# Attention and FFN on one core: values matmuls in pairs of key tiles, maxima transposed in one piece

## The edit

The values matmuls of key tiles 0 and 1 run together in a unit's fourth block, counted as above, those of key tiles 2 and 3 in the second block of the next round, right ahead of the probability sums; the other two blocks have none. There are four probability buffers, one for each key tile. The maxima are kept as (head, tile) columns, so that one transpose gives a 16 x 128 tile, where four gave 4 x 512; the two copies of it and the source of its DMAs have that shape. The attention copy runs in the second block, behind the last exponential, and the load of x_v stays where it was.

```diff
-LAG_PV = 9
+LAG_PV = (11, 13)
+LAG_V = 6
-        probs = sb("probs", [P, RING, GH, SEQ])
+        probs = sb("probs", [P, T, GH, SEQ])
-        neg_hi = sb("neg_hi", [GH, SEQ], F32R)
-        neg_lo = sb("neg_lo", [GH, SEQ], F32R)
+        neg_hi = sb("neg_hi", [GH * T, P], F32R)
+        neg_lo = sb("neg_lo", [GH * T, P], F32R)
-        row_neg = sb("row_neg", [P, NG, T, GH])
+        row_neg = sb("row_neg", [P, NG, GH, T])
...
-                wait(sp, pv_done, (b.u(g) - 1) * T)
+                wait(sp, pv_done, (b.u(g) - 1) * 2)
...
-                for t in range(T):
-                    last = nc.tensor.transpose(ps_m[0:GH, 0, t * P:(t + 1) * P], row_neg[:, g, t, :], ident[:])
-                last.then_inc(negt_ready, 1)
+                nc.tensor.transpose(ps_m[0:GH * T, 0, 0:P], row_neg[:, g, :, :].rearrange("p j t -> p (j t)"),
+                                    ident[:]).then_inc(negt_ready, 1)
...
-            def values(s, i):
-                b, v = at(s, i, LAG_PV), (i - LAG_PV) % BLOCKS
+            def values(s, i, pair):
+                b = at(s, i, LAG_PV[pair])
                 if not b:
                     return
-                g, k = v // 4, v % 4
-                here = (2 * b.r + g) * 4 + k
-                pe.wait_ge(exp_done, b.u(g) * (GH * T) + (k + 1) * GH)
-                if k == 0:
+                g = (i - LAG_PV[pair]) % BLOCKS // 4
+                pe.wait_ge(exp_done, b.u(g) * (GH * T) + (2 * pair + 2) * GH)
+                if pair == 0:
                     pe.wait_ge(xv_loaded[g], b.n * 16 + 16)
                     wait(pe, attn_copied, b.u(g))
-                for j in range(GH):
-                    h = g * GH + j
-                    last = mm(ps_pv[BLK * j:BLK * (j + 1), 0, :], x_v[:, k, h * DH:(h + 1) * DH],
-                              probs[:, here % RING, j, :], start=(k == 0), stop=(k == T - 1))
+                for k in (2 * pair, 2 * pair + 1):
+                    for j in range(GH):
+                        h = g * GH + j
+                        last = mm(ps_pv[BLK * j:BLK * (j + 1), 0, :], x_v[:, k, h * DH:(h + 1) * DH],
+                                  probs[:, k, j, :], start=(k == 0), stop=(k == T - 1))
                 last.then_inc(pv_done, 1)
...
-                    values(s, i)
+                    if i % 4 == 3:
+                        values(s, i, 0)
                     if i % 4 == 1:
+                        values(s, i, 1)
                         prob_sums(s, i)
...
-                    wait(act, pv_done, u * T + k - 2)
+                    wait(act, pv_done, (u - 1) * 2 + k // 2 + 1)
                 if j % 2 == 0:
-                    wait(act, add_done, u * (2 * (T - 1)) + (2 * k - 2 * (T - 1) if k < 3 else 0) + j // 2 + 1)
-                nc.scalar.activation(probs[:, here % RING, j, :], ps_st[:, j % 2, :], ACT.Exp).then_inc(exp_done, 1)
+                    wait(act, add_done, (u - 1) * (2 * (T - 1)) + 2 * (max(k, 1) - 1) + j // 2 + 1)
+                nc.scalar.activation(probs[:, k, j, :], ps_st[:, j % 2, :], ACT.Exp).then_inc(exp_done, 1)
...
-                    if i % 4 == 0:
+                    exps(s, i, 3)
+                    if i % 4 == 1:
                         copy_attention(s, i)
-                    exps(s, i, 3)
...
-                    v.tensor_reduce(row_neg[:, g, q, j:j + 1], ps_s[:, q % 2, :], AX.X, ALU.max,
+                    v.tensor_reduce(row_neg[:, g, j, q:q + 1], ps_s[:, q % 2, :], AX.X, ALU.max,
```

More of the change, by code:

```diff
@@ L150, in build @@
         mid_sb = small("mid_sb", [BLK, H, DH + 1])
-        assert at_byte <= RING * GH * tile_bytes
+        assert at_byte <= T * GH * tile_bytes
         k_stack = sb("k_stack", [P, RING * GH, SEQ], F32R)
@@ L359, in blocks @@
                             spread_c(b, i // 4)
-                        if b := at(s, i, LAG_PV - 3):
-                            load_v(b, (i - LAG_PV + 3) % BLOCKS // 4)
+                        if b := at(s, i, LAG_V):
+                            load_v(b, (i - LAG_V) % BLOCKS // 4)
                         if i == 6:
@@ L411, in add_tiles @@
                     wait(pool, sum_ready, u)
-                    nc.gpsimd.tensor_tensor(total, probs[:, (here - 1) % RING, heads, :], probs[:, here % RING, heads, :],
+                    nc.gpsimd.tensor_tensor(total, probs[:, 0, heads, :], probs[:, 1, heads, :],
                                             ALU.add).then_inc(add_done, 1)
@@ L415, in add_tiles @@
                     pool.wait_ge(add_done, u * (2 * (T - 1)) + 2 * (k - 2) + pair + 1)
-                    nc.gpsimd.tensor_tensor(total, total, probs[:, here % RING, heads, :],
+                    nc.gpsimd.tensor_tensor(total, total, probs[:, k, heads, :],
                                             ALU.add).then_inc(add_done, 1)
@@ L806, in high_neg @@
                     act.wait_ge(negt_ready, b.u((i - LAG_NEG) % BLOCKS // 4) + 1)
-                    nc.scalar.copy(neg_hi[:], ps_m[0:GH, 0, :]).then_inc(neghi_done, 1)
+                    nc.scalar.copy(neg_hi[:], ps_m[0:GH * T, 0, 0:P]).then_inc(neghi_done, 1)
             def exps(s, i, j):
@@ L814, in exps @@
                 u = b.u(g)
-                here = (2 * b.r + g) * 4 + k
                 act.wait_ge(st_ready, u * (GH * T) + k * GH + j + 1)
                 if j == 0:
-                    wait(act, pv_done, u * T + k - 2)
+                    wait(act, pv_done, (u - 1) * 2 + k // 2 + 1)
                 if j % 2 == 0:
-                    wait(act, add_done, u * (2 * (T - 1)) + (2 * k - 2 * (T - 1) if k < 3 else 0) + j // 2 + 1)
-                nc.scalar.activation(probs[:, here % RING, j, :], ps_st[:, j % 2, :], ACT.Exp).then_inc(exp_done, 1)
+                    wait(act, add_done, (u - 1) * (2 * (T - 1)) + 2 * (max(k, 1) - 1) + j // 2 + 1)
+                nc.scalar.activation(probs[:, k, j, :], ps_st[:, j % 2, :], ACT.Exp).then_inc(exp_done, 1)
             def copy_attention(s, i):
-                if b := at(s, i, LAG_PV + 3):
-                    g = (i - LAG_PV - 3) % BLOCKS // 4
-                    act.wait_ge(pv_done, b.u(g) * T + T)
+                if b := at(s, i, LAG_PV[1]):
+                    g = (i - LAG_PV[1]) % BLOCKS // 4
+                    act.wait_ge(pv_done, b.u(g) * 2 + 2)
                     wait(act, proj_ready, b.u(g) - 1)
@@ L1008, in low_neg @@
                     dve.wait_ge(neghi_done, b.u((i - LAG_NEG) % BLOCKS // 4) + 1)
-                    v.tensor_tensor(neg_lo[:], ps_m[0:GH, 0, :], neg_hi[:].bitcast(F32), ALU.subtract).then_inc(neglo_done, 1)
+                    v.tensor_tensor(neg_lo[:], ps_m[0:GH * T, 0, 0:P], neg_hi[:].bitcast(F32), ALU.subtract).then_inc(neglo_done, 1)
             def invert_sums(s, i):
```

## The program it belongs to

```python
q, k, v = lowrank(xh, Uq, Vq, bq), lowrank(xh, Uk, Vk, bk), lowrank(xh, Uv, Vv, bv)
scores = einsum('bqhd,bkhd->bhqk', q, k) / DH ** 0.5
out = einsum('bhqk,bkhd->bqhd', softmax(scores), v)
x = layernorm(x + out)
h = silu(x @ wg.T) * (x @ wu.T)          # weights: integers / 127
x = layernorm(x + h @ wd.T)
```

## The kernel as it stood

| | |
|---|---|
| time, median of 3 runs | 1816.13 us (1814.16 to 1819.2) |
| profiled execution, own time | 1814.32 us, span 1812.5 us |
| mean granted TensorE clock | 0.98 of full |
| busy: TensorE (PE) / its weight loads (PEld) | 94% / 62% |
| busy: VectorE (DVE) / ScalarE (ACT) / GpSimd (POOL) | 70% / 63% / 77% |
| chain of waits: PE / DMA / issue / DVE / POOL / ACT | 84% / 5% / 4% / 3% / 3% / 2% |

### Profiler output for the unedited kernel

One profiled execution on the slowest core, in us unless ns is written; L12 is line 12 of the kernel. 1 busy time (PEld: TensorE's weight loads), 2 busy tenths in 40 slices (PEclk: granted clock), 3 DMA queues, 4 the chain that ended last, 5 costly groups with the idle time before them and its releaser, 6 DMA issues.

```text
span 1812.5 us, 33440 instructions
## 1 busy us (share of the span) xinstructions
PE 1700.6 (94%) x9704; PEld 1117.6 (62%) x9704; DVE 1274.2 (70%) x2422; ACT 1141.0 (63%) x2122; POOL 1395.0 (77%) x903
## 2 busy tenths in 40 slices
PE   5677999999999999999999999999999999999986
PEld 4343666666666666666666666666666666666654
DVE  4655777776777777677777767777776777777744
ACT  1345676666676666666666666666666676666653
POOL 0246888887898788789878878987887898688883
PEclk9789999999999999999999999999999999999999
DMA  4544455445445544544554454455445445445300
GB/s 107 94 93 93 94 118 91 100 100 108 104 100 112 98 98 95 108 106 99 111 96 100 96 107 105 97 114 95 101 96 108 104 99 112 88 98 105 71 25 24
DMA packets 114068, 175.20 MB, mean 97 GB/s; under 512 B 16704, under 2 KB 51136, under 8 KB 113856
## 3 DMA queue, kind: packets, MB, share of 16 engines
q1 hardware_dynamic: 113856, 172.62, 45.6%
HBM read 53.02 MB, written 16.78 MB: 39 GB/s over the span
## 4 chain that ended last, share of the span: by engine, by line
PE 84%; DMA 5%; issue 4%; DVE 3%; POOL 3%; ACT 2%; SPq 0%; ACTq 0%; POOLq 0%; DVEq 0%
PE ps_f L696 17%; PE ps_st L621 14%; PE ps_s L599 13%; PE ps_pv L636 13%; PE ps_f L710 10%; DMA g_stack<-c_rows 5%; PE ps_m L667 3%; PE ps_m L647 3%; PE ps_m L566 2%; PE ps_m L678 2%; PE ps_m L609 2%; PE ps_m L657 1%; POOL hid_lo L446 1%; PE ps_m L586 1%; PE ps_m L587 1%
## 5 line engine op out<-in xcount | busy, mean ns | idle before, releaser
L1003 DVE TENSOR_REDUCE row_neg<-ps_s 128x1 f32<-128x512 f32 x1024 | 687.5, 679 | 281.4 <-PE ps_s L599 274.8
L821 ACT ACTIVATE probs<-ps_st 128x512 f32<-128x512 f32 x1024 | 599.1, 597 | 281.1 <-PE ps_st L621 232.4
L416 POOL TENSOR_TENSOR tile_sum<-tile_sum,probs 128x1024 f32<-128x1024 f32 x256 | 607.1, 2388 | 8.6 <-ACT probs L821 8.6
L621 PE MATMUL ps_st<-g_stack,k_stack 100*128 100x512 f32 x1024 | 454.7, 445 | 24.3 <-issue 23.9
L599 PE MATMUL ps_s<-k_stack,g_stack 98*128 98x512 f32 x1024 | 421.1, 412 | 43.2 <-issue 17.3
L696 PE MATMUL ps_f<-x_t,gu_hi 128*128 128x512 f32 x1536 | 424.0, 399 | 6.3 <-DVE tanh_g L1050 3.7
L412 POOL TENSOR_TENSOR tile_sum<-probs 128x1024 f32<-128x1024 f32 x128 | 303.3, 2391 | 102.4 <-ACT probs L821 72.9
L696 PEld LDWEIGHTS ps_f<-x_t,gu_hi 128*128 128x128 f32 x1536 | 287.2, 189 | 79.0 <-DVE tanh_g L1050 6.6
L621 PEld LDWEIGHTS ps_st<-g_stack,k_stack 100*128 100x128 f32 x1024 | 196.5, 192 | 220.6 <-issue 134.2
L636 PE MATMUL ps_pv<-probs,x_v 128*32 128x512 f32 x2048 | 277.0, 613 | 0.0
L446 POOL TENSOR_TENSOR hid_lo<-hid,hid_hi 128x512 fp32r<-128x512 f32 x192 | 245.9, 1287 | 15.6 <-ACT hid_hi L862 15.1
(11 more groups left out here) (113 smaller groups left out, 1712.4 us busy)
## 6 DMA issues: line engine op xcount, KB each, us to landing
k_stack<-xt SPq DMA_DIRECT2D x256, 128.0 KB, 2.5
g_stack<-gt_hi SPq DMA_DIRECT2D x128, 256.0 KB
x_a<-in_L_attn_x SPq DMA_DIRECT2D x32, 512.0 KB, 5.8
k_stack<-xt SPq DMA_DIRECT2D x256, 64.0 KB, 2.1
g_stack<-gt_lo SPq DMA_DIRECT2D x64, 256.0 KB
x_v<-in_L_attn_x SPq DMA_DIRECT2D x64, 256.0 KB, 4.3
x_r<-in_L_attn_x SPq DMA_DIRECT2D x32, 512.0 KB, 5.1
out_x<-x SPq DMA_DIRECT2D x32, 512.0 KB, 2.6
```

The source lines that it names most:

```text
L416: nc.gpsimd.tensor_tensor(total, total, probs[:, here % RING, heads, :], ALU.add).then_inc(add_done, 1)
L621: mm(ps_st[:, j % 2, :], k_stack[0:ROWS, slot, k * P:(k + 1) * P], g_stack[0:ROWS, slot, :], start=True, stop=True).then_inc(st_ready, 1)
L821: nc.scalar.activation(probs[:, here % RING, j, :], ps_st[:, j % 2, :], ACT.Exp).then_inc(exp_done, 1)
L1003: v.tensor_reduce(row_neg[:, g, q, j:j + 1], ps_s[:, q % 2, :], AX.X, ALU.max, negate=True).then_inc(max_done, 1)
```

## Forecast, written ahead of the run

TensorE's matmuls were taken to bound the kernel, with c_rows binding in second units. First units 32 us less, second units 17 us more, leaving 15 us, less 5 us for VectorE and ScalarE: 1806 us, range 1778 to 1834.

## On the chip

New time over old: 1.0281, so slower.

The kernel became slower: 1868.72 us (median of 4 runs, 1866.93 to 1870.3) against 1817.66 us before in the same comparison, a ratio of 1.0281 with a 95% interval of 1.0266 to 1.0295. That is 51 us more, 0.8 us for each of the 64 units.

A forecast was written before the change was run, and what follows sets the result against it.

The forecast's parts named there:

- What TensorE saves: Per unit on TensorE: 0.66 us from two fewer 32-column clusters, 0.33 us from one transpose for four; 0.99 us together.
- The second unit of a batch, 0.5 us slower: In these 32 units the c_rows transfer binds and the heavier block delays the transfer chain: 0.5 us slower each, 17 us.
- The first unit of a batch, 0.99 us faster because the transfers have slack there: In these 32 units about 2 us of slack lets the full 0.99 us saving through: 32 us less.
- The 2 us of slack: In a batch's first unit, the transfers were taken to have about 2 us to spare.
- 5 us taken off for VectorE and ScalarE: Across the kernel, their work per block stays while the block shrinks: 5 us off the gain.
- The way to the other side, 1848 us with the transfers binding in every unit: The transfer chain binds in all units, 64 x 0.5 us, giving 1848 us; chance of slower 0.25.
- The transpose of the maxima by itself: Per unit, one maxima transpose, estimated 0.11 us, replaces four taking 0.44 us: 0.33 us less.

## Looking back

### Why the prediction was wrong

The cause: the values call of each block was work that TensorE did while it would otherwise have waited for ScalarE, VectorE or a transfer. A batch takes eight blocks, four for each of its two units. Taking the values call out of every second block saved 1.9 us of TensorE's work per batch and laid bare 3.7 us of waiting, in just those four blocks (the first, third, fifth and seventh). Three runs show it. With one values call per block again and the new buffers and maxima kept, the kernel took 1810 us against 1815 us before. With 120 us of useless matmuls added to the emptied blocks it took 1866 us, no more than the 1869 us of the change itself, while the same matmuls added to the kernel before cost 91 us.

**What TensorE saves: right.** The forecast was that TensorE saves 0.99 us per unit, from two fewer passages in and out of the 32-column matmuls and one transpose for four. The trace after has 1.85 us for a pair of key tiles, 0.43 us once behind it, and 0.11 us for the transpose, as forecast.

**The second unit of a batch, 0.5 us slower: right in kind, too small.** The forecast was that the transfer of c_rows, the last operand that the unit's first score matmul waits for, binds there and takes the saving back, and more, because the block with two values calls delays the chain of transfers. The trace bears out that it binds in these units alone, before and after. Their four blocks grew by 0.94 us in sum. The wait for c_rows went from 6.6 to 24.4 us in the middle 1200 us; another 0.45 us of a batch was VectorE's in the unit's first block. The way was a little different: the operand g was ready earlier against the operand c than before (4.9 us ahead for 4.1), but SyncE was still issuing the eight k transfers of the unit, and the last g transfer, which c_rows follows, was issued 1.99 us ahead of c for 2.46.

**The first unit of a batch, 0.99 us faster because the transfers have slack there: this step failed.** The transfers didn't bind there (no wait for c_rows in these units), but others did. The unit's four blocks became 0.81 us longer in sum. In the first of them the whole saving turned into a wait, 1.14 us: the x1 transposes need the PSUM bank that x was just transposed into, ScalarE and VectorE take 0.59 and 0.70 us to read it out, and the values call had stood in that gap. Moving those transposes, and their copies, behind 0.47 us of score matmuls brought the kernel from 1869 to 1855 us. In the third block, 0.61 us went to waiting for ScalarE's exponentials behind its norm and its hidden copy. The difference to the forecast, 1.8 us times 32, is 58 of the 63 us by which the time was missed. (The 2 us of slack that the forecast gave the transfers here stands in no row. An estimate: if c_rows landed 7.5 us after the issue of the last g transfer, as it did in the second units, it was there 3.9 us after c was ready, 0.3 us before TensorE came.)

**5 us taken off for VectorE and ScalarE: mis-sized.** The forecast gave no working for it beyond their work per block, which stays while the block shrinks. What counts is the order within a block: in this kernel scores run at most two tiles ahead of the maxima, and key scores two ahead of the exponentials, so TensorE stops at the first long queue, whatever the total. The term was 1.14 + 0.61 + 0.45 us per batch, 70 us in all; the first two are the first unit's loss, told above.

**The way to the other side, 1848 us with the transfers binding in every unit:** it named too few waits; the kernel took 1869 us with the transfers binding in the second units alone. Where the pairs were put in each unit's other two blocks, the wait for c_rows went away, and the kernel still took 1841 us, as three of the four blocks emptied then waited for VectorE or GpSimd instead.

**The transpose of the maxima by itself** was worth 21 us by the forecast's 0.33 us per unit; alone, with the buffers, it brought 5 us (ratio 0.997, 0.9948 to 0.9992). In the first unit the third block got the whole 0.33 us; in the second unit the seventh got 0.13 us, as the wait for c_rows grew, and the eighth took 0.36 us longer.

Open stays why single issues on SyncE take over 0.9 us for 0.6 more often than before (in 12 of 21 batches, for 2), and what lengthens the eighth block with the transpose alone.

### What to carry to other kernels

Before work is moved on a busy engine, look in the timeline at what the other engines do during it: if it stands between a hand-over and its next use, it is cover, and saving or moving it yields a wait. To see whether a block still belongs to an engine, add useless work of that engine to it: where the time doesn't move, the block is another's. A saving of a few tenths of a microsecond per block is only kept where the block's other chains are shorter by more than that.

### What the runs showed of the hardware that was not expected

- Passing from full-width matmuls to the 32-column ones and back cost 0.33 us each time (0.13 in, 0.20 out into a score matmul), and merging them did save that; it is the schedule that lost more.
- A 16 KB transfer (c_rows), issued behind three 256 KB transfers to g_stack, could be used 4.9 to 5.5 us after its issue in the kernel before and 4.6 to 6.0 us in the kernel after (chain of waits, 400 to 1600 us). Counted from the issue of the last 256 KB transfer it was 7.4 to 7.9 us in both, although c_rows itself was issued 1.4 to 2.6 us behind that one.
- SyncE issued one transfer every 0.64 us, so the eight to k_stack held back the next by 5 us.
- A PSUM bank that ScalarE and then VectorE read before its next use is out of TensorE's use for about 1.4 us (0.59 + 0.70 us and the gaps between).
